# Order of the first slot: turns of graph 1 behind its leading products, and the aggregate's lower part ahead of two statistics of group 1

**Profile.** The page is one execution under the profiler, slowest core; times in us unless marked ns, Lnnn a source line. Parts: engine busy times, 40 slices in busy tenths (PEclk is TensorE's granted clock), DMA queues, the critical chain, the costliest instruction groups (busy, mean ns, idle before and its releaser), DMA issues.

```text
span 822.3 us, 12130 instructions
## 1 busy us (share of the span) xinstructions
PE 817.5 (99%) x4119; PEld 685.9 (83%) x4119; DVE 671.0 (82%) x1119; ACT 545.4 (66%) x936; POOL 45.1 (5%) x81
## 2 busy tenths in 40 slices
PE   9999999999999999999999999999999999999998
PEld 8888888888888888888888888888888888888887
DVE  6888778887788878888788787888878788887776
ACT  6767667676666767667666676666766577566664
POOL 5011000110001100011000110001100011000000
PEclk9999999999999999999999999999999999999999
DMA  4432444234442353333434334343342433423213
GB/s 167 109 122 77 128 154 128 77 96 126 136 128 77 102 152 103 128 99 102 134 98 130 101 126 128 102 126 113 98 125 99 131 124 102 128 84 104 95 52 103
DMA packets 59470, 92.75 MB, mean 113 GB/s; under 512 B 6592, under 2 KB 38592, under 8 KB 59456
## 3 DMA queue, kind: packets, MB, share of 16 engines
q1 hardware_dynamic: 59024, 91.91, 36.7%
q10 hardware_dynamic: 432, 0.66, 0.2%
HBM read 51.65 MB, written 40.89 MB: 113 GB/s over the span
## 4 chain that ended last, share of the span: by engine, by line
PE 99%; DVE 0%; ACT 0%; issue 0%; DVEq 0%
PE z_ps L786 11%; PE z_ps L792 11%; PE z_ps L788 11%; PE cand_ps L786 11%; PE cand_ps L792 11%; PE cand_ps L788 11%; PE r_ps L786 5%; PE r_ps L792 5%; PE r_ps L788 5%; PE agg_ps L813 5%; PE agg_ps L812 5%; PE agg_ps L816 5%; PE agg_ps L978 1%; PE z_ps L934 0%; DVE cand L764 0%; PE agg_ps L947 0%
## 5 line engine op out<-in xcount | busy, mean ns | idle before, releaser
L431 ACT ACTIVATE r_gate<-r_gate,gate_bias 128x512 f32<-128x512 f32 x96 | 69.6, 725 | 87.9 <-DVE r_gate L601 87.9
L601 DVE TENSOR_TENSOR r_gate<-r_ps,shared 128x512 f32<-128x512 f32 x96 | 66.3, 690 | 67.5 <-PE r_ps L792 67.5
L422 ACT ACTIVATE agg_hi<-agg_ps 128x512 fp32r<-128x512 f32 x96 | 57.3, 598 | 70.2 <-PE agg_ps L816 70.2
L416 ACT ACTIVATE cand<-cand_ps,gate_bias 128x512 f32<-128x512 f32 x94 | 64.9, 690 | 57.4 <-PE cand_ps L792 57.3
L812 PE MATMUL agg_ps<-adj_hi,nat_hi 128*128 128x256 f32 x376 | 96.5, 280 | 0.0
L813 PE MATMUL agg_ps<-adj_lo,nat_hi 128*128 128x256 f32 x376 | 96.3, 279 | 0.0
L426 ACT ACTIVATE shared<-z_ps 128x512 f32<-128x512 f32 x96 | 56.7, 591 | 35.7 <-PE z_ps L792 35.7
L611 DVE TENSOR_TENSOR rh_lo<-r_gate,rh_hi 128x1024 fp32r<-128x1024 f32 x48 | 58.8, 1224 | 24.7 <-ACT rh_hi L437 24.2
L581 DVE TENSOR_TENSOR cand<-z_gate,cand 128x512 f32<-128x512 f32 x94 | 64.6, 687 | 15.8 <-ACT cand L416 15.8
L788 PE MATMUL z_ps<-state_hi,u_lo 128*128 128x512 f32 x192 | 76.1, 396 | 0.0
L788 PE MATMUL r_ps<-agg_hi,w_lo 128*128 128x512 f32 x192 | 76.0, 396 | 0.0
(11 more groups left out here) (142 smaller groups left out, 1855.4 us busy)
## 6 DMA issues: line engine op xcount, KB each, us to landing
h_scratch<-h_blocks SPq DMA_DIRECT2D x248, 128.0 KB, 2.4
h_rows<-h_scratch SPq DMA_DIRECT2D x47, 512.0 KB, 3.3
x_out<-in_x_dram SPq DMA_DIRECT2D x16, 512.0 KB, 4.3
x_in<-in_x_dram SPq DMA_DIRECT2D x15, 512.0 KB, 5.2
h_t<-h_scratch SPq DMA_DIRECT2D x15, 512.0 KB, 3.3
out_dram<-x_out SPq DMA_DIRECT2D x15, 512.0 KB, 2.8
rows_w<-in_L_gnn_w_w_dram SPq DMA_DIRECT2D x3, 512.0 KB, 7.2
x_in<-in_x_dram SPq DMA_DIRECT2D x2, 256.0 KB, 4.0
```

The costliest lines, as they stand in the source:

```text
L416: nc.scalar.activation(cand[:, c], cand_ps[c][:], ACT.Tanh, bias=gate_bias[:, 2, c:c + 1]).then_inc(cand_done, 1)
L431: nc.scalar.activation(r_gate[:, c], r_gate[:, c], ACT.Sigmoid, bias=gate_bias[:, 1, c:c + 1]).then_inc(r_done, 1)
L601: nc.vector.tensor_tensor(r_gate[:, c], r_ps[c][:], shared[:, c], ALU.add).then_inc(r_pre_done, 1)
```

**Timings so far.**

| what | value |
|---|---|
| time, median of 3 runs | 824.03 us (823.95 to 824.04) |
| the profiled execution | 824.13 us, its span 822.3 us |
| TensorE (PE) busy | 817.5 us, 99% of the span |
| VectorE (DVE), ScalarE (ACT), GpSimd (POOL) busy | 671.0, 545.4, 45.1 us |
| the chain that ended last | PE 99% |
| TensorE idle before its first state product (12.44 us) | 0.24 us |
| granted TensorE clock, mean | 1.0 of full speed |

**Task.**

```python
h = jnp.maximum(_layernorm(x, axis=-1), 0.0)
h0 = h
for _ in range(3):
    a_in = jnp.einsum('nm,bmd->bnd', adj, h)
    av = jnp.concatenate([a_in, a_in], axis=-1)
    z = jax.nn.sigmoid(_lin(av, w3_w, w3_b) + _lin(h, u3_w, u3_b))
    r = jax.nn.sigmoid(_lin(av, w4_w, w4_b) + _lin(h, u3_w, u3_b))
    hv = jnp.tanh(_lin(av, w5_w, w5_b) + _lin(r * h, u5_w, u5_b))
    h = (1.0 - z) * h + z * hv
return x + h
```

**Modification.** On TensorE the four products of a graph with the lower part of `adj` become a function of their own. For graph 0 they stay where they were; for graph 1 they now follow the turns of its rows. On VectorE the four statistics of group 1 are taken in two halves: two ahead of the lower part of the state, as before, and two behind the lower part of the aggregate, which moves ahead of `first_var_eps`. No instruction is added or taken away.

```diff
             dve.wait_ge(x_loaded[1], 16)
-            first_stats(1, range(RC))
+            first_stats(1, range(NC))
             relu_state_lo(0, cand_ps)
+            save_agg_lo(0)
+            first_stats(1, range(NC, RC))
             first_var_eps(3, 1, range(RC))
-            save_agg_lo(0)
             mat_lo("w4")
             first_shift(3, 1, range(RC))
             mat_lo("u5")
...
                     if rc == 0:
                         turn_mat("u5")
+
+            def first_aggregate_adj_lo(b):
+                cols_b = slice(N * b, N * (b + 1))
                 if b == 0:
                     pe.wait_ge(mat_lo_set["adj"], 1)
                 for c in range(NC):
...
             first_aggregate_hi(0)
+            first_aggregate_adj_lo(0)
             pe.wait_ge(centred_done, 1)
             turn_first_rows(0, 0, cand_ps)
             first_aggregate_lo(0)
...
             first_aggregate_hi(1)
             pe.wait_ge(h0_done, 1)
             turn_first_rows(0, 1, cand_ps)
+            first_aggregate_adj_lo(1)
             first_aggregate_lo(1)
             pe.wait_ge(mat_lo_set["u3"], 1)
             state_product(0, 0)
```

**After the run.** Change in run time: +0.17%.

The changed kernel takes 825.38 us (median of 20 runs, 825.08 to 825.69) against 824.02 us (20 runs) for the kernel before on the same chip: 1.36 us more, ratio 1.0017, 95% interval [1.0011, 1.0023]. Its profiled span is 823.6 us, 1.3 us longer, at a mean granted clock of 0.999.

The account below looks back on a forecast made before the run. TensorE, busy 99% of the span, was taken to bound the kernel, so any stall gained in the first slot stays to the end. Sum: 824.03 + 1.4 - 0.1 of slack = 825.3 us, range 824.2 to 825.9.

Parts of the forecast that it names:

- Earlier turns bring nothing: TensorE, first slot: graph 1's turns start at 10.80 instead of 11.27 us, but w4's lower part takes the gain back.
- TensorE's 0.24 us of idle time: TensorE, ahead of the first state product: this idle time can go, but w4's lower part near 15.5 us takes it back.
- The size of the delay: VectorE, group 1's sums: var_eps starts near 15.4 instead of 13.97 us, 1.4 us late, behind the states' and aggregate's lower parts.
- the second pair of statistics: VectorE, group 1: two statistics now stand behind the aggregate's lower part, priced at 0.70 us ahead of the sums.
- The way to the end: GpSimd's rows 1.4 us later delay VectorE's blocks; TensorE waits first for w5's lower part (about 0.8 us), then the state.
- The slack: Chain from group 1's rows to the state's lower part at 30.09 us: next to no slack, 0.1 us taken off.
- The forecast's other way: GpSimd's rows run faster beside idle VectorE and the blocks' chain has a microsecond of slack: kernel ends at 823.8 us.

**Why the prediction was right.**

**The main cause.** The forecast was 825.3 us, the measured time 825.38. The change finishes the normalisation statistics of group 1 (var_eps) 1.51 us later on VectorE, mainly because the two lower parts of the aggregate now run ahead of them. Everything that builds group 1's first state hangs on var_eps: GpSimd's power, its rows, VectorE's block transposes, and all that stands behind those in VectorE's order. With the kernel before left as it was, except that those sums moved behind the aggregate's lower parts, the kernel took 825.14 us instead of 824.04 (ratio 1.0013, interval [1.0004, 1.0022]). In that run w4's lower part came no later and TensorE's order was the old one, so neither can be the cause of its loss. In every changed kernel that was run, the time lost is the lateness of VectorE's first block transposes, within 0.05 us (traces lined up by the start of group 1's statistics; the changed kernel's starts 0.09 us early, so that 0.09 is added to its times here and below):

| kernel | blocks late, us | time lost, us |
|---|---|---|
| earlier turns on TensorE alone | -0.09 | -0.06 |
| earlier turns and split statistics, aggregate's lower part back | 0.32 | 0.37 |
| the whole change, GpSimd's bias sums ahead of its power | 0.98 | 1.01 |
| sums alone behind the aggregate's lower part | 1.05 | 1.10 |
| the whole change | 1.38 | 1.36 |

var_eps was as late in the third of these as in the last (1.52 and 1.51 us): what counts is when the blocks can start.

**Earlier turns bring nothing: right.** The forecast had the turns 0.47 us earlier, TensorE's 0.24 us of idle time gone, and the gain taken back by w4's lower part. The turns came 0.47 us sooner, and the idle time went. With this half of the change alone the time was 823.98 against 824.04 us, no difference. Alone, it is used up by VectorE, which starts the state's lower part only after four statistics, at 12.32 us of that trace (12.36 before); with VectorE's reordering, by the wait for w4's lower part, forecast near 15.5 and measured at 15.55 us (15.46 + 0.09).

**The size of the delay: right to 0.1 us.** var_eps was forecast near 15.4 us, 1.4 late, and came at 15.48 (15.39 + 0.09), 1.51 late. The two lower parts took 1.21 and 1.19 us, priced at 1.20 each; the term that was too small is the second pair of statistics, priced at 0.70 us, which took 0.78 (14.19 to 14.97). The aggregate ahead of the sums is the large part (1.10 us of time when the sums alone were moved). The split of the statistics is the small one: with the split and the earlier turns kept but the aggregate put back, the time was 824.41 us, 0.37 above before, and the trace had all of VectorE's list 0.31 us late. VectorE sits 0.17 us idle between the halves, waiting for the state, and the two pairs take 0.74 to 0.75 us each where the four together took 1.40. The 0.37 us by itself is not clear of the timing's interval ([0.9995, 1.0013]).

**The way to the end: right, with one wait left out.** The forecast had TensorE wait first for the lower part of w5, the candidate's matrix (0.8 us, measured 0.8 at the weight load), and then for the state. Before these came the wait for the lower part of w4, the reset's matrix (0.5 us), and one that the forecast left out, for that of w3, the update's (0.4 us). Lateness of TensorE, with the two traces' starts lined up:

| first matmul of | before | after + 0.09 | late |
|---|---|---|---|
| first reset product | 16.23 | 16.29 | 0.06 |
| first update product | 19.10 | 19.33 | 0.23 |
| first candidate product | 21.90 | 22.79 | 0.89 |
| state product of group 1, second half | 31.77 | 33.14 | 1.37 |

So the waits for w4 and w3 did not add to the sum. TensorE was a little late already when it waited for w5, and that wait ended when w5's lower part came, whatever had gone before: with the sums alone moved there was no wait for w4, and the first candidate product again began 2.54 us after the blocks (2.53 in the changed kernel). Here only the last arrival counted. That the rows of GpSimd set it is shown by the run that moved GpSimd's four bias sums out of their way: rows, blocks and state came 0.4 us sooner with nothing else touched, while TensorE's waits for w4 and w3 stayed the same. The time fell by 0.33 us, which the timing alone would not separate from noise. The other 1.01 us stayed, because ScalarE's half of the same rows and what stands behind it on VectorE wait for the same late var_eps.

**The slack: right in size, but a guess.** The forecast took off 0.1 us of slack and gave no row for it. var_eps was 1.51 us late and the blocks 1.38: in the kernel before, 0.87 us lay between the end of GpSimd's power (15.23) and its rows (16.10), and 0.72 us afterwards (16.66 to 17.38). By their times, the rows before started only when VectorE had written their shift (15.84 to 15.99), and afterwards the shift (16.69) was there before the bias sums were done. The delay was 0.11 us more than forecast and the slack a little more too, so the two misses in part cancel: that 825.3 lies within 0.1 us of the measured time is partly luck. From the blocks to the state (1.38 us late at both ends) there was none. The forecast's other way, GpSimd's rows running faster and a microsecond of slack behind the blocks, did not come: the rows took 1.50 us in both kernels, and the state was as late as the blocks.

**Where it stays.** TensorE is busy for 99% of the span, and the first slot is one of 48 (16 groups, three steps each; not 96). The second half of group 1's state product and the first product of the next aggregate are both 1.28 us later on the profile's scale, and the span is 1.3 us longer. Behind that state product neither trace lists a wait of TensorE in which it could have been made up. What VectorE's half of the change does without TensorE's was not run.

**What to carry to other kernels.**

Before work is moved ahead of a short instruction on an in-order engine, follow what that instruction feeds: here 0.17 us of VectorE work (var_eps) carried a chain over GpSimd, the block transposes and a round trip of the gates, with about 0.1 us of slack over 16 us, while the aggregate's lower part, which was moved ahead, was not what TensorE waited for. Here, with a busiest engine that has no waits later, the delay in the first slot was paid in full at the end, and the earlier turns paid nothing, because the other input of the same product did not come earlier.

TensorE's busy time is no measure of such a loss. It rose from 817.5 to 818.2 us as the kernel became slower, and the share stayed 99%; the waits of the weight loads show it. The Trainium skill's page "Perfetto Trace Analysis" (Identifying the Most-Contended Engine) says that the busy share of matmuls is no good measure of how close a kernel is to roofline, and names the busy share of the weight loads among those to use instead. No run here sets either against a roofline. For a loss of 0.17% neither was fine enough: the weight loads' busy share was 83% in both kernels, and only their waits showed it.

**What the runs showed of the hardware.**

A wait between two matmuls of one merged row can show as a longer row and not as idle time. The two matmuls with the lower part of group 1's state are one row of 0.63 us where they run back to back, and of 0.70 us in the first half of the product, which waits 0.2 us in the kernel before; after the change that row is 1.09 us long, and 0.7 us of waits are listed at the weight loads. A matmul behind a wait was also listed longer: the first of the candidate product took 0.50 us behind its wait, and 0.40 us before the change, without one. The granted clock stayed at 1.00 in the stretches from 10 to 34 us in spite of these waits, so no part of the loss is the clock's.
